# Attention sums made beside the values and turned in 32 by 32 blocks on VectorE, in a two-layer gated cross-attention kernel

**Profile.** One profiled execution on the slowest core, in us unless ns is written; L12 is line 12 of the kernel. 1 busy time (PEld: TensorE's weight loads), 2 busy tenths in 40 slices (PEclk: granted clock), 3 DMA queues, 4 the chain that ended last, 5 costly groups with the idle time before them and its releaser, 6 DMA issues.

```text
span 53.7 us, 1518 instructions; the slowest of 8 cores (52.2 to 53.7 us)
## 1 busy us (share of the span) xinstructions
PE 47.8 (89%) x561; PEld 35.5 (66%) x561; DVE 37.0 (69%) x125; ACT 29.6 (55%) x70; POOL 25.9 (48%) x56
## 2 busy tenths in 40 slices
PE   4999997999999999999999999999999895997400
PEld 2337684687666696676799999999999562633000
DVE  3915699978983577644884788598946957966740
ACT  0760684366998198966997492256295404325300
POOL 5996399501988899954482400000940043273200
PEclk9999999999999999999999999999888999999999
DMA  0397989999200000000000000000000000000011
GB/s 0 94 300 116 222 241 284 354 342 337 94 15 0 0 0 12 0 6 0 12 0 0 0 6 0 0 12 0 6 0 0 0 0 0 0 0 0 0 49 49
DMA packets 1735, 3.42 MB, mean 64 GB/s; under 512 B 192, under 2 KB 1344, under 8 KB 1472
## 3 DMA queue, kind: packets, MB, share of 16 engines
q1 hardware_dynamic: 1440, 3.12, 20.4%
q10 hardware_dynamic: 288, 0.22, 1.2%
HBM read 3.20 MB, written 0.13 MB: 62 GB/s over the span
## 4 chain that ended last, share of the span: by engine, by line
PE 77%; DVE 11%; issue 3%; ACT 3%; POOL 1%; DVEq 0%
PE ps L1164 13%; PE ps L1100 9%; PE ps L1220 7%; PE ps L1032 4%; PE ps L1067 4%; PE ps L1035 4%; PE ps L1146 4%; PE ps L1147 3%; PE ps L1148 3%; PE ps L1072 3%; DVE acc L824 3%; PE ps L1229 2%; DVE x L861 1%; PE ps L1201 1%; PE ps L1076 1%
## 5 line engine op out<-in xcount | busy, mean ns | idle before, releaser
L379 POOL TENSOR_TENSOR rstd<-mv,half_neg 128x1 f32<-128x1 f32 (+1 forms) x7 | 4.1, 583 | 14.5 <-DVE mv L670 14.4
L1220 PE MATMUL ps<-const-float32-0.0 128*128 128x512 bf16 x26 | 8.4, 465 | 0.8 <-PEq L1302 0.8
L1164 PE MATMUL ps<-w_sb,h_sb 128*128 128x128 f32 x64 | 8.8, 291 | 0.0
L1164 PEld LDWEIGHTS ps<-w_sb,h_sb 128*128 128x128 f32 x64 | 8.2, 204 | 0.0
L571 ACT ACTIVATE probs<-ps 128x512 f32<-128x512 f32 x10 | 5.6, 596 | 2.3 <-PE ps L1072 2.0
L824 DVE SCALAR_TENSOR_TENSOR acc<-ps,wx,acc 128x128 f32<-128x128 f32 x14 | 4.9, 351 | 2.2 <-PE ps L1164 1.7
L752 DVE TENSOR_REDUCE neg_max<-ps 128x4 f16<-128x616 f32 x8 | 6.2, 802 | 0.2 <-PE ps L1035 0.2
L596 ACT ACTIVATE h_sb<-ps 128x512 f32<-128x512 f32 x8 | 4.7, 591 | 2.4 <-PE ps L1148 2.3
L1146 PE MATMUL ps<-xn_hi,w_hi 128*128 128x128 f16 x32 | 5.8, 222 | 0.0
L1148 PE MATMUL ps<-xn_hi,w_lo 128*128 128x128 f16 x32 | 5.8, 221 | 0.0
L1147 PE MATMUL ps<-xn_lo,w_hi 128*128 128x128 f16 x32 | 5.8, 221 | 0.0
(11 more groups left out here) (207 smaller groups left out, 112.2 us busy)
## 6 DMA issues: line engine op xcount, KB each, us to landing
w_sb<-w SPq DMA_DIRECT2D x2, 1024.0 KB, 11.3
rest_sb<-w_rest SPq DMA_DIRECT2D x1, 263.5 KB, 6.6
ctxw_sb<-w_ctx SPq DMA_DIRECT2D x1, 193.0 KB, 5.5
mask_sb<-mask SPq DMA_DIRECT2D x1, 154.0 KB, 3.8
ctx_wk_sb<-ctx_wk ACTq DMA_DIRECT2D x1, 147.5 KB, 3.4
x_sb<-x SPq DMA_DIRECT2D x1, 128.0 KB, 3.2
out<-x SPq DMA_DIRECT2D x2, 64.0 KB, 1.6
wq<-w_q ACTq DMA_DIRECT2D x1, 64.0 KB, 4.5
```

Source lines behind the costliest of these rows:

```text
L1164: last = nc.tensor.matmul(down_place(s, e), h_sb[:, s, 2 * e + c, :], w2_sb[:, 2 * e + c, :], start=(c == 0), stop=(c == 1))
L1220: nc.tensor.matmul(bank(idle), zero.broadcast_to([P, P]), zero.broadcast_to([P, 4 * P]), start=True, stop=True)
```

**Old kernel.**

| | before |
|---|---|
| time, median of 3 | 55.31 us (54.93 to 55.38) |
| the profiled execution's own time | 55.46 us |
| span of its slowest core (core 7) | 53.7 us (cores 52.2 to 53.7) |
| mean granted TensorE clock, cores 0 to 3 / 4 to 7 | 1.000, median / 0.973, median |
| PE busy | 47.8 us, 89% of the span |
| DVE busy | 37.0 us, 69% |
| ACT busy | 29.6 us, 55% |
| POOL busy | 25.9 us, 48% |
| chain that ended last, by engine | PE 77%, DVE 11%, issue 3%, ACT 3% |
| weighted values and sums (L1100) on that chain | 9% |

**Reference program.**

```python
x = x + tanh(g_xattn[0]) * L0_xattn(layernorm(x), ctx, ctx, mask)   # 16 heads of 8
x = x + tanh(g_ffn[0])   * L0_ffn(layernorm(x))                     # 8 experts, best 2, silu
x = x + tanh(g_xattn[1]) * L1_xattn(layernorm(x), ctx)              # one head, cosine features
x = x + tanh(g_ffn[1])   * L1_ffn(layernorm(x))                     # fp8 product

def L0_xattn(q_in, k_in, v_in, mask):
    q = einsum('bsd,hdk->bhsk', q_in, Wq) / scale
    k = einsum('bsd,hdk->bhsk', k_in, Wk) / scale
    v = einsum('bsd,hdk->bhsk', v_in, Wv)
    scores = where(mask == 0, -1e9, einsum('bhsk,bhtk->bhst', q, k))
    out = einsum('bhst,bhtk->bhsk', softmax(scores), v)             # heads joined to 128
    return out @ Wu + bu
```

**Change tried.**

- A head's 32 columns of values have room beyond the 8 that are used. The ninth is now set to one, so that one product gives values and sum. Each group g then has its own 128 columns in PSUM (`o[r, P*g:P*g+P]`), where before one 128-column block served all groups and a second held the sums.
- A main unit (u < 4) issues 4 matmuls in the source in place of 8; the fifth unit issues 16 in place of 8. The trace counts two records for each, and four of them run side by side.
- `normalize`: before, a reciprocal over 128x128 and one multiplication. Now a transpose of the 128x512 result in 32x32 blocks from PSUM to PSUM, a reciprocal of 16 sums per partition, a multiplication with these broadcast, and a block transpose of 128x128 back.
- `kc` (second layer's keys) and `v1` (its values) move on TensorE ahead of the first `row`; `z` ahead of `row:0:2`; `cen` behind `max:1:1`, where `v1` stood. ScalarE's copies move too (`v1` ahead of the first exponential, `cen` into tile 1's).
- The mask of the first row scores is written to PSUM first (`rb`), ahead of the queries; the other row scores keep their order. `fill:0:5` and one of `fill:0:2` go.

```diff
-                warm:7:9 kx x_t fill:7:2 wq fill:7:2 k_cp fill:7:6 q q:1 vx fill:0:2 q_t fill:0:5 row q_t:1
-                row:0:1 kc cen row:0:2 max z row:0:3 sc sc:0:1 row:1
+                warm:7:9 kx x_t fill:7:2 wq fill:7:2 k_cp fill:7:6 q q:1 vx fill:0:1 rb q_t kc v1 row q_t:1
+                row:0:1 z row:0:2 max row:0:3 sc sc:0:1 row:1
                 av max:0:1 row:1:1 row:1:2 sc:0:2 av:0:1 row:1:3 max:1 sc:0:3 sc:0:4 av:0:2 av:0:3 av:0:4 sc:1
-                sc:1:1 max:1:1 v1 proj av:1 sc:1:2 sc:1:3 av:1:1 xn1_t sc:1:4 av:1:2 av:1:3 av:1:4 up up:0:1 wqk
+                sc:1:1 max:1:1 cen proj av:1 sc:1:2 sc:1:3 av:1:1 xn1_t sc:1:4 av:1:2 av:1:3 av:1:4 up up:0:1 wqk
...
+                nc.gpsimd.memset(v_col[:, :, :, DK], 1.0)
+                nc.gpsimd.tensor_copy(vrest_col[:, :, :, DK],
+                                      cst("own_group").unsqueeze(2).broadcast_to([P, NG, HG])).then_inc(pool_zeros, 1)
...
             def normalize(s, _):
                 dve.wait_ge(av_mm[s], 1)
-                o = av_place(s)
-                settled(nc.vector.reciprocal(inv_sum[:, s, :], o[:, P:2 * P]))
-                nc.vector.tensor_tensor(att_t[:, s, :], o[:, 0:P], inv_sum[:, s, :], ALU.mult
-                                        ).then_inc(att_t_ready[s], 1)
+                if s == 0:
+                    dve.wait_ge(max_done[ST - 1], NG)
+                settled(nc.vector.transpose(bank(AVTB), av_place(s)))
+                settled(nc.vector.reciprocal(inv_sum[:, s, :, :], turned_av()[:, :, :, DK]))
+                settled(nc.vector.tensor_tensor(att_s[:, s, :, :].rearrange("p b (g k) -> p g b k", k=DK),
+                                                turned_av()[:, :, :, 0:DK],
+                                                inv_sum[:, s, :, :].unsqueeze(3).broadcast_to(
+                                                    [P, NG, P // ROWS, DK]), ALU.mult))
+                nc.vector.transpose(att_t[:, s, :], att_s[:, s, :, :].rearrange("p b c -> p (b c)")
+                                    ).then_inc(att_t_ready[s], 1)
...
             def row_scores(s, g):
 
+                masked = s == 0 and g == 0
...
                 for i in range(2):
-                    nc.tensor.matmul(o[:, 2 * i:2 * i + 2, :], qst[:, s, g, :], kdiag[:, g, 2 * i:2 * i + 2, :],
-                                     start=True, stop=False)
-                for i in range(2):
+                    last = nc.tensor.matmul(o[:, 2 * i:2 * i + 2, :], qst[:, s, g, :], kdiag[:, g, 2 * i:2 * i + 2, :],
+                                            start=not masked, stop=masked)
+                for i in () if masked else range(2):
...
             def weighted_v(s, u):
...
                 o = av_place(s)
-                for part in range(2):
+                for g in ((u,) if u < NG else range(NG)):
                     for j in range(HG):
                         r = slice(ROWS * j, ROWS * j + ROWS)
-                        at = P * u + ROWS * j
-                        if u < NG:
-                            v = v_col[:, at:at + ROWS] if part == 0 else one_col[:, ROWS * u:ROWS * u + ROWS]
-                        else:
-                            v = vrest_col[:, j, :] if part == 0 else onerest_col[:, :]
-                        last = nc.tensor.matmul(o[r, P * part:P * part + P], v, probs[:, s, u, P * j:P * j + P],
-                                                start=(u == 0 and part == 0), stop=(u == NG and part == 1),
+                        v = v_col[:, g, j, :] if u < NG else vrest_col[:, g, j, :]
+                        last = nc.tensor.matmul(o[r, P * g:P * g + P], v, probs[:, s, u, P * j:P * j + P],
+                                                start=(u == 0), stop=(u == NG and g == NG - 1),
                                                 skip_group_check=True)
```

More of the change, by code:

```diff
@@ L25 @@
 MROW = 3 * DK
-VB_G = P + DK
 E_N, F_N = 8, 256
@@ L124, in flamingo_half @@
         kdiag = sb("kdiag", [P, NG, HG, T], F16)
[L125 to L128, removed]
+        v_col = sb("v_col", [P, NG, HG, ROWS], F32)
+        vrest_col = sb("vrest_col", [P, NG, HG, ROWS], F32)
         kz = sb("kz", [P, T], F32)
@@ L163, in flamingo_half @@
         probs = sb("probs", [P, ST, UNITS, HG * P], F32)
-        inv_sum = sb("inv_sum", [P, ST, P], F32)
+        inv_sum = sb("inv_sum", [P, ST, NG, P // ROWS], F32)
+        att_s = sb("att_s", [P, ST, P // ROWS, P // HG], F32)
         att_t = sb("att_t", [P, ST, P], F32)
@@ L214, in flamingo_half @@
         ps = stack.enter_context(nc.psum_tensor("ps", [P, 8, 512], F32))
-        ROWB, VB, V1B, SCB, QB, AVB, TB, UPB, DOWNB = 0, 6, 2, 4, (5, 7), (6, 3), 7, 0, (7, 6)
-        KB, XB, WQB, CTXB = 6, 5, 4, 5
-        QFRONTB, QBACKB = (4, 5), (3, 7)
+        ROWB, VB, V1B, SCB, QB, AVB, TB, UPB, DOWNB = 0, 6, 6, 4, (5, 7), (6, 3), 7, 0, (7, 6)
+        KB, XB, WQB, CENB, CTXB, AVTB = 6, 5, 4, 1, 5, 2
+        KC_AT, Z_AT = slice(P, P + T), slice(P + T, P + 2 * T)
+        QFRONTB, QBACKB = (4, 4), (3, 7)
         K_PLAIN, K_LOW = range(2)
@@ L243, in in_parts, with turned_av @@
             return t.rearrange("p (b r k) -> p b r k", r=ROWS // DK, k=DK)[:, :, r, :]
+        def turned_av():
+            return bank(AVTB).rearrange("p (g b r) -> p g b r", g=NG, r=ROWS)
         def av_place(s):
-            return ps[:, AVB[s], 0:2 * P]
+            return ps[:, AVB[s], 0:NG * P]
         def down_place(s, e):
@@ L251, in down_place @@
             return ps[:, n, D * (e % 2):D * (e % 2) + D]
-        def in_blocks(t, rows):
-            return t[0:rows, :].rearrange("p (g r) -> p g r", r=VB_G)[:, :, 0:P].rearrange(
-                "p g (j c) -> p g j c", c=ROWS)[:, :, :, 0:DK]
         (x_in, mask_in, wq0_in, ctx_in, ctxw_in, rest_in, w1_in, w2_in, kern_in, wv0_in, stored) = sems(
@@ L315, in flamingo_half @@
             "scalar": listed("""
-                idents k_hi x_t wq k_front q_hi q_hi:1 q_front q_both:1 kc cen vhi z gates sc sc:0:1 w_up w_up:0:1
-                sc:0:2 sc:0:3 sc:0:4 w_up:0:2 sc:1 sc:1:1 w_up:0:3 sc:1:2 sc:1:3 xn1_t sc:1:4 khat up up:0:1 wqk
-                gate v1 up:0:2 xn1_t:1 up:0:3 up:1 gate:1 up:1:1 x2_t up:1:2 up:1:3 s1 p1_t x2_t:1 s1:1 p1_t:1 xu
+                idents k_hi x_t wq k_front q_hi q_hi:1 q_front kc q_both:1 vhi z gates v1 sc sc:0:1 w_up w_up:0:1
+                sc:0:2 sc:0:3 sc:0:4 w_up:0:2 sc:1 sc:1:1 w_up:0:3 cen sc:1:2 sc:1:3 xn1_t sc:1:4 khat up up:0:1 wqk
+                gate up:0:2 xn1_t:1 up:0:3 up:1 gate:1 up:1:1 x2_t up:1:2 up:1:3 s1 p1_t x2_t:1 s1:1 p1_t:1 xu
                 xq xu:1 xq:1 ys ys:1
@@ L370, in zeros @@
                 nc.gpsimd.memset(bias_rest[:], 0.0)
-                nc.gpsimd.memset(one_col[:], 0.0).then_inc(pool_zeros, 1)
+                nc.gpsimd.memset(vrest_col[:], 0.0).then_inc(pool_zeros, 1)
             def inverse_deviation(n, s):
@@ L392, in sum_blocks @@
                 pool.wait_ge(pool_zeros, 1)
-                nc.gpsimd.memset(one_col[:, :].rearrange("p (g r) -> p g r", g=NG)[:, :, 0:DK], 1.0)
-                nc.gpsimd.tensor_copy(onerest_col[:, :].rearrange("p (g k) -> p g k", k=DK),
-                                      cst("own_group").unsqueeze(2).broadcast_to([P, NG, DK])).then_inc(pool_zeros, 1)
+                nc.gpsimd.memset(v_col[:, :, :, DK], 1.0)
+                nc.gpsimd.tensor_copy(vrest_col[:, :, :, DK],
+                                      cst("own_group").unsqueeze(2).broadcast_to([P, NG, HG])).then_inc(pool_zeros, 1)
             def residual(*_):
@@ L499, in values @@
                 act.wait_ge(pool_zeros, 1)
-                nc.scalar.activation(in_blocks(v_col, P), ps[:, VB, 0:P].rearrange("p (g j k) -> p g j k", j=HG, k=DK),
+                nc.scalar.activation(v_col[:, :, :, 0:DK], ps[:, VB, 0:P].rearrange("p (g j k) -> p g j k", j=HG, k=DK),
                                      ACT.Copy).then_inc(v_ready, 1)
@@ L504, in second_values @@
                 act.wait_ge(v1_mm, 1)
+                act.wait_ge(v_ready, 2)
                 act.wait_ge(gates_set, 1)
@@ L518, in centred_weights @@
                 act.wait_ge(wqc_mm, 1)
-                nc.scalar.activation(wq_c[:, :], ps[:, WQB, 0:P], ACT.Copy).then_inc(wqc_set, 1)
+                nc.scalar.activation(wq_c[:, :], ps[:, CENB, 0:P], ACT.Copy).then_inc(wqc_set, 1)
             def up_weights(_, u):
@@ L560, in context_features @@
                 act.wait_ge(kc_mm, 1)
-                nc.scalar.activation(kz[:, :], ps[:, CTXB, 0:T], ACT.Identity, bias=w_c("bk1")).then_inc(kc_ready, 1)
+                nc.scalar.activation(kz[:, :], ps[:, CTXB, KC_AT], ACT.Identity, bias=w_c("bk1")).then_inc(kc_ready, 1)
             def cosine_arguments(*_):
                 act.wait_ge(z_mm, 1)
-                nc.scalar.activation(z_k[:, :], ps[:, CTXB, T:2 * T], ACT.Identity, bias=w_c("br1")
+                nc.scalar.activation(z_k[:, :], ps[:, CTXB, Z_AT], ACT.Identity, bias=w_c("br1")
```

(29 more changed lines are left out.)

**Estimate beforehand.** TensorE's gapless list was taken as the bound. Gross savings of nearly 2 us, most of it turning into waiting behind the fifth unit and longer normalization, left 0.1 to 0.4 us: about 55.1 us, range 54.5 to 55.7.

**After the run.** The edit cost 1.5% of the run time.

| | before | after |
|---|---|---|
| time, median of 4 | 55.34 us (54.93 to 55.38) | 55.85 us (55.69 to 55.98) |
| ratio to before, 95% interval | | 1.0146 [1.0106, 1.0185] |
| span of the slowest core | 53.7 us (core 7) | 54.2 us (core 2) |
| median span of the eight cores | 52.75 us | 53.6 us |
| PE / DVE / ACT busy, slowest core | 47.8 / 37.0 / 29.6 us | 47.0 / 37.3 / 29.8 us |

By the ratio the change made the kernel about 0.8 us slower, though TensorE shows 0.5 us less of busy time (median of the eight cores: 46.94 before, 46.45 after). The ratio and its interval are estimated apart from the two medians, whose own quotient is 1.009; the traces bear out the larger figure, as the median span grew by 0.85 us.

A forecast was written before the change was run, and what follows sets the result against it.

The forecast's parts named there:

- tile 0's sums would end 0.65 us earlier: Ahead of tile 0's normalization: its sums end some 0.65 us earlier, so the projection comes earlier too.
- the shorter main units (the first four of a tile) would pay 4 x 0.25 us: TensorE's weighted values: each main unit loses one group, the fifth gains two, so a tile saves about 0.55 us.
- half of the 0.5 us shed at the front would come through: Front of the list: a mask and two small products go, some 0.5 us; VectorE's row maxima let perhaps half through.
- moving the second layer's values out of the middle (0.45 us, with 0.2 back) would help: Middle of TensorE's list: the second values leave, 0.45 us, with 0.2 coming back for the moved centring.
- TensorE's list, busy without a gap, was the bound: Where the change acts, waits run through TensorE's gapless list; what leaves it counts unless a new wait replaces it.
- four groups behind the fifth unit's exponential would cost time: Fifth unit: its four groups, 0.9 us, follow the exponential they need, where before they took half of that.
- The normalization: VectorE's normalization, 0.96 + 0.29 us before, takes 1.6 us with transpose, reciprocals, product and turn back: 0.35 longer.
- The strongest case for slower: Normalization's PSUM transpose takes 1.3 us, projection slips 0.3; about 55.8 us. Chance of slower by over 1%: 0.15.
- the projection would come 0.3 to 0.4 us earlier: Tile 0's projection, behind the normalization, comes 0.3 to 0.4 us earlier because the sums end earlier.
- tile 1's last exponential moves with tile 0's projection: Tile 1's last exponential, ending at 25.96 us before, moves with the projection to about 25.6.
- TensorE's work is unchanged from the up products on: After tile 1's fifth-unit products, ending at 26.5 us against 26.65 before, TensorE's work is unchanged.

The follow-up runs named there:

- the new order alone: Changed kernel with the weighted values, ones and normalization of the kernel before, only the order of work new; 54.68 against 55.05 us, ratio 0.9937.

**Why the prediction was wrong.**

Forecast were 55.1 us and a gain of 0.1 to 0.4; measured were 55.85 against 55.34 us, ratio 1.0146. The main cause: what the change lengthened stands right behind the last input of its stage and counts in full, while what it shortened stands mostly beside waits and counts little. The attention's weighted products are made in five units for each tile of 128 rows, and the fifth, for the last 26 context rows, waits for the tile's last exponential. With the fifth unit's products cut from four groups of columns to two, which is the number before, the kernel took 54.97 against 55.05 us (0.9984 instead of 1.0146). That is the larger part, 0.89 us in the traces, 0.44 in each tile. The longer normalization of tile 0 is the second: with its first transpose shortened by 0.40 us the ratio was 1.0076. With both cuts it was 0.9904, so the two add. A third part is small, 0.12 us from the longer normalization of tile 1. Against them stands a gain of 0.40 us ahead of tile 0's fifth unit.

- **That tile 0's sums would end 0.65 us earlier: this step failed.** VectorE could begin the normalization 0.09 us later than before, at 20.08 against 19.99 us. With about 0.45 us for two more groups, my figure implied that the fifth unit's products come some 1.1 us earlier. They came 0.35 earlier (0.40 counted from the first row maximum), and the 0.44 us of the two extra groups used that up. The next two points say where the 1.1 us went.
- **That the shorter main units (the first four of a tile) would pay 4 x 0.25 us: wrong.** I expected most of the gain to turn into waiting, but behind tile 0's sums, not ahead of them. Halving one shortens TensorE's list by 0.22 us (0.58 to 0.36 between starts), so it is 0.88 us a tile. Set beside the kernel with the new order alone, tile 0's fifth unit gained 0.23 us from it. The reason, read from the list and the traces: the first unit stands ahead of VectorE's second addition of tile 0's maxima, which comes 5.00 us after the first row maximum with the new order alone and 4.99 with the halved units. The third and fourth stand behind the tile's last scores, beside ScalarE's exponentials, and the fifth unit starts 0.05 us after the last of these before and after. Only the second stands in front of scores that are waited for, and it pays: from that second addition to the fifth unit it is 4.37 us with the new order alone and 4.16 with the halved units. In tile 1 they bring 0.03: from tile 0's projection to tile 1's fifth unit it is 4.11 us before and 4.08 after, since the projection, the layer norm on VectorE and GpSimd, the turn and the last exponential follow each other there.
- **That half of the 0.5 us shed at the front would come through: somewhat less did, 0.17 us.** The first exponential came 0.34 us earlier, but VectorE's second addition of tile 0's maxima only 0.04 us (14.78 against 14.82). From the first row maximum on VectorE goes nearly without a pause, 0.8 us a maximum, and a shorter list of TensorE in front of that chain just waits for it. With the new order alone tile 0's fifth unit came 0.17 us earlier, and the kernel took 0.9937 of the time before.
- **That moving the second layer's values out of the middle (0.45 us, with 0.2 back) would help: it did not, there.** They stood right ahead of tile 0's projection, which starts 0.15 us after the normalization's end in the kernel before, in the changed one and with the new order alone. TensorE made them in time that it would else have waited.
- **That TensorE's list, busy without a gap, was the bound: wrong at the places that decide.** Before the change, too, the projection started 0.15 us behind the normalization, and each tile's fifth unit 0.05 us behind the last exponential. The list reached these steps no later than their inputs came, so what leaves it between the making of such an input and the step only lengthens the wait.
- **That four groups behind the fifth unit's exponential would cost time: right, and in tile 1 sized too small.** A group costs the 0.22 us that I counted. But I set 0.9 us for four groups beside 0.69 us for two in tile 1 (from the exponential's end to the up products, the first of the expert layer), 0.2 more. Measured on one footing it is 0.62 before and 1.06 after, 0.44 more.
- **The normalization: right.** Forecast was 1.6 us, 0.35 longer; measured 1.69, 0.41 longer. The reciprocal fell from 0.96 to 0.26 us, but the transposes of 0.73 and 0.31 us are more than the 0.70 saved. The strongest case for slower was a transpose from PSUM to PSUM at twice a plain pass, 1.3 us, and with the fifth unit's extra wait it gave 55.8 us. The time came out near that, but in part by luck: the extra wait came, the slow transpose did not. The transpose takes 0.33 us for 128 columns and 0.73 for 512, so 0.40 for 384 more, or 1.04 ns a column; a row maximum takes 0.31 us for 154 columns and 0.80 for 616, or 1.06 ns a column. The Trainium skill, Vector Engine (DVE) Microarchitecture Reference, section 3.8, says of the transpose mode of the array that reorders the lanes that it is "Pipelined to sustain one element per cycle per lane"; by that rule the transpose is a plain pass, and these rows agree.
- **That the projection would come 0.3 to 0.4 us earlier: wrong, it came 0.50 later.** Everything behind it in the list waited too.
- **That tile 1's last exponential moves with tile 0's projection: right**, +0.47 for +0.50, only in the other direction.
- **That TensorE's work is unchanged from the up products on: nearly right for the time.** At full clock this stretch grew from 15.19 to 15.31 us, since tile 1's projection now waits for its longer normalization. With tile 1's first transpose shortened by 0.40 us it was 15.19 again, and the ratio 1.013.

**What to carry to other kernels.**

Moving work from the units that are hidden to the unit that waits for the last input can be a loss even when the total falls: here TensorE had two groups less to do in each tile, and the kernel took longer. Before counting what leaves a busy engine's list, look which of its steps start right when an input arrives, even where no idle time shows. A distance that is the same on every core (here 0.05 us behind an exponential, 0.15 behind the normalization) is a sign of such a step. What stands behind it counts in full, here 0.44 us in each tile; what stands ahead of it counts only until the input arrives. An operation made cheaper by a change of layout must pay for the layout's own passes: 0.70 us saved on a reciprocal did not pay for 1.04 us of transposes. And count stages from an event that starts them on each core, and at the same granted clock: here medians of absolute times hid a step of 0.12 us. Whether the two extra groups could be placed ahead of the last exponential was not tried.

**What the runs showed of the hardware.**

- A busy share can mislead: before the change TensorE showed as busy all the time from 10 to 26.65 us (up to there, idle times of 0.17 and 0.25 us show), and yet of 0.88 us of products taken from each tile's main units 0.23 came through in tile 0 and 0.03 in tile 1. The profile's rows for matmuls overlap and have modelled ends, so short waits don't appear as idle time.
- VectorE's reciprocal is far from a plain pass: 0.96 us for 128 columns side by side and 0.26 for 16 that lie 32 apart, both from PSUM. If the spacing costs nothing, which was not tried, that is 0.70 us for 112, or 6.3 ns a column, six times the transpose's 1.04 ns.
- Four products of 32 output columns, side by side in f32, took 0.22 us a group. The 1.08 us shown for four groups of the fifth unit and the 0.64 for two differ by 0.44, so a group costs 0.22 there as well, and 0.2 us are the tail of the last record.
